# Pairwise field products: the first chunk of output takes three fields, in place of one field and then two

### Which function is being tuned?

```python
xw = jnp.einsum('bfd,de->bfe', inputs, w)          # inputs 512 x 40 x 64, w 64 x 64, float32
p = xw[:, PAIR_I, :] * inputs[:, PAIR_J, :]        # PAIR_I, PAIR_J = triu_indices(40, k=1)
return p.reshape(B, -1)                            # 512 x 49920
```

### What was edited?

The first two chunks, of one field and of two fields of tile 0, become one chunk of three fields. There are 22 chunks and 22 stores in place of 23; the later chunks hold the same fields and move by one slot in the turn. The buffers of the four slots hold 159, 160, 160 and 159 pairs in place of 159, 159, 160 and 160.

```diff
-CHUNK_FIELDS = [1, 2, 3, 3, 4, 5, 9, 14, 4, 5, 6, 8, 15, 4, 5, 6, 8, 16, 4, 5, 6, 8, 15]
+CHUNK_FIELDS = [3, 3, 3, 4, 5, 9, 14, 4, 5, 6, 8, 15, 4, 5, 6, 8, 16, 4, 5, 6, 8, 15]
 SLOTS = 4
```

### Where does the old version spend its time?

The page is one execution under the profiler, slowest core; times in us unless marked ns, Lnnn a source line. Parts: engine busy times, 40 slices in busy tenths (PEclk is TensorE's granted clock), DMA queues, the critical chain, the costliest instruction groups (busy, mean ns, idle before and its releaser), DMA issues.

```text
span 255.1 us, 1139 instructions
## 1 busy us (share of the span) xinstructions
PE 67.3 (26%) x400; PEld 50.1 (20%) x400; DVE 218.8 (86%) x156; ACT 28.3 (11%) x82; POOL 0.7 (0%) x6
## 2 busy tenths in 40 slices
PE   3899720222452205053720222503000000000000
PEld 2677510111331103032410121302000000000000
DVE  0999999999999999999999999999999999920000
ACT  3344110010310101012111010103000000000000
POOL 1000000000000000000000000000000000000000
DMA  7999999999999999999999999999999999999994
GB/s 270 451 355 416 451 433 435 441 407 467 407 457 408 456 401 479 406 429 434 448 399 460 436 438 417 415 478 413 415 453 434 422 451 424 409 479 421 413 444 197
DMA packets 4053, 107.58 MB, mean 422 GB/s; under 512 B 592, under 2 KB 592, under 8 KB 720
## 3 DMA queue, kind: packets, MB, share of 16 engines
q1 hardware_dynamic: 3888, 107.48, 98.3%
q10 hardware_dynamic: 160, 0.03, 0.1%
HBM read 5.28 MB, written 102.24 MB: 421 GB/s over the span
## 4 chain that ended last, share of the span: by engine, by line
DVE 84%; DMA 2%; issue 2%; DVEq 0%; SPq 0%
DVE products L235 84%; DMA x_sb<-x_dram 2%; DVEq L50 0%; SPq L90 0%; DVEq L228 0%
## 5 line engine op out<-in xcount | busy, mean ns | idle before, releaser
L235 DVE TENSOR_TENSOR products<-xw_sb,x_sb 128x2496 f32<-128x2496 f32 (+12 forms) x156 | 218.8, 1480 | 6.3 <-DMA x_sb<-x_dram 6.3
L137 PE MATMUL xw_ps<-w_twice,xT_sb 64*128 64x64 f32 x312 | 43.4, 430 | 103.4 <-ACT xT_sb L173 103.3
L137 PEld LDWEIGHTS xw_ps<-w_twice,xT_sb 64*128 64x128 f32 x312 | 36.9, 320 | 115.9 <-ACT xT_sb L173 111.0
L181 ACT COPY xw_sb<-xw_ps 128x256 f32<-128x256 f32 x39 | 14.7, 376 | 139.0 <-DVE products L235 128.8
L117 PE MATMUL xT_ps<-ident,x_sb 128*128 128x128 f32 x80 | 26.1, 442 | 3.6 <-DMA x_sb<-x_dram 3.6
L173 ACT COPY xT_sb<-xT_ps 128x256 f32<-128x256 f32 x40 | 15.2, 380 | 4.0 <-PE xT_ps L117 3.7
L117 PEld LDWEIGHTS xT_ps<-ident,x_sb 128*128 128x128 f32 x80 | 12.3, 209 | 7.6 <-issue 3.6
L127 PE MATMUL xw_ps<-w_twice,xT_sb 64*128 64x64 f32 x8 | 2.2, 431 | 1.5 <-DMA w_twice<-w_dram 1.5
L127 PEld LDWEIGHTS xw_ps<-w_twice,xT_sb 64*128 64x128 f32 x8 | 1.9, 320 | 2.1 <-DMA w_twice<-w_dram 1.7
L173 ACT ACT_TABLE_LOAD x1 | 1.3, 1283 | 1.9 <-issue 1.9
L189 ACT COPY xw_sb<-xw_ps 128x128 f32<-128x128 f32 x2 | 0.5, 266 | 3.1 <-PE xw_ps L127 3.1
## 6 DMA issues: line engine op xcount, KB each, us to landing
out_dram<-products SPq DMA_DIRECT2D x3, 5088.0 KB, 25.4
out_dram<-products SPq DMA_DIRECT2D x2, 5120.0 KB, 25.2
out_dram<-products SPq DMA_DIRECT2D x2, 4992.0 KB, 27.2
out_dram<-products SPq DMA_DIRECT2D x2, 4960.0 KB, 17.3
out_dram<-products SPq DMA_DIRECT2D x2, 4896.0 KB, 17.6
out_dram<-products SPq DMA_DIRECT2D x2, 4672.0 KB, 24.1
out_dram<-products SPq DMA_DIRECT2D x2, 3840.0 KB, 22.3
out_dram<-products SPq DMA_DIRECT2D x1, 4736.0 KB, 20.3
```

The costliest lines, as they stand in the source:

```text
L137: last = nc.tensor.matmul(xw_ps[g % 2][:, side, pair * dim:(pair + 1) * dim], xT_sb[d_rows, g % 2, pair, :], w_twice[d_rows, :], start=Tru ...
L181: nc.scalar.copy(xw_sb[:, g * GROUP * dim:(g + 1) * GROUP * dim].rearrange("p (pair side e) -> p side pair e", side=PAIR, e=dim), xw_ps[g ...
L235: last = nc.vector.tensor_tensor(products[slot][:, at:at + later * dim].rearrange("p (j e) -> p j e", e=dim), xw_sb[:, i * dim:(i + 1) * d ...
```

### How fast was the old version?

| what | value |
|---|---|
| time, median of 3 runs | 256.89 us (256.7 to 257.04) |
| time of the profiled execution | 256.93 us |
| its span in the trace | 255.1 us |
| VectorE busy | 218.8 us (86%) |
| TensorE matmuls busy | 67.3 us (26%) |
| ScalarE busy | 28.3 us (11%) |
| read from HBM, written to it | 5.28 MB, 102.24 MB |
| mean rate of the DMA engines | 422 GB/s |

### What happened to the run time?

Run time stayed within half a per cent, down by 0.29%.

The changed kernel takes 256.12 us (median of 10 executions, 255.91 to 256.82), against 256.89 us before (256.7 to 257.04). The ratio is 0.9971, with a 95% interval from 0.9962 to 0.998: 0.77 us, or 0.3%, faster.

A forecast was written before the change was run, and what follows sets the result against it. The output's path to memory was taken to bound the kernel. A loss of 0.1 to 0.5 us against a gain of 0.1 to 0.3 us summed to about +0.1 us, not visible: 257.0 us, between 256.3 and 257.9.

The forecast's parts named there:

- What bounds the kernel: Whole kernel: the output's path to memory bounds it, with the queue of loads and stores busy for 98.3% of the span.
- The time lost to an empty queue: At the start, between the loads running out and the first store's traffic at 15.7 us: 0.1 to 0.5 us lost.
- The step that failed: Start of the kernel before: the first store, issued at 9.11 us, is not served then; the last load lands at 16.4 us.
- The row that was misread: Kernel before, 15 to 16 us: 193 GB/s at a busy share of 0.52 looks like the last of the loads.
- One transfer less: Stores: one transfer of 128 rows and its completion less, estimated to win 0.1 to 0.3 us.
- The rival: Start: engines done loading at 14 us idle until 16 us, up to 1.5 us never made up; 258.2 us; slower: 0.27.

### Why was the prediction wrong?

The kernel was forecast at 257.0 us, the same as before. It takes 256.12 us, 0.77 us less than the 256.89 us before (ratio 0.9971, interval 0.9962 to 0.998). That lies below the range, which began at 256.3 us.

- **What bounds the kernel** was right. The transfer queue is busy for 98% of the span, and time lost in it at the start comes back in full at the end: with the first store of the changed kernel held until all loads had landed (issued at 15.4 us), its queue was empty from 15 to 16 us, 1.49 us per queue engine were idle in place of 0.43 us, and it took 257.25 us in place of 256.12 us.
- **The time lost to an empty queue**, forecast as 0.1 to 0.5 us, was right in size, with some luck. In the trace of a usual execution (256.06 us) the store is issued at 14.35 us, as forecast (14.4 us), and 0.43 us per queue engine are idle. But its first packet starts at 15.20 us and not at 15.7 us, and the loads end by 15.06 us, where they had been expected to run out at about 15.7 us: both ends of the gap were put at least half a microsecond too late.
- **The step that failed** is the sentence that the first store of the kernel before, issued at 9.11 us, "is not served then". That it is not served was right: its first packet starts at 15.75 us. It was then counted as if waiting were free, so that the sum set against the loss only 0.1 to 0.3 us for the transfer saved, and nothing for loads that run faster. The main cause of the faster kernel is that the waiting store slowed the last loads. Their packets of 20 KB took 0.906 us on average before and 0.761 us after, eight per engine, so 1.16 us. Less the 0.43 us that are now idle, 0.7 us are won, of the 0.77 us measured.
- **That it is the store's early issue**, and not the number of chunks or the slots, is shown by one line. With all 23 chunks of the kernel before kept and its first store only held back to 14.3 us, load packets took 0.762 us and the kernel 256.33 us, against 256.92 us beside it. The changed kernel with the slots of before still took 256.16 us, and the first three fields as three chunks, with the first store at 9.4 us, took 256.90 us.
- **The row that was misread.** The rate of 193 GB/s at a busy share of 0.52 from 15 to 16 us was taken for the loads running out. By the packet records the engines were busy all through that microsecond, with load packets that took up to 1.8 us in place of 0.76 us. A packet seems to be counted where it starts: in the changed kernel, with packets of normal length, the queue share from 13 to 14 us is 0.95 to 1.05; before it was 1.47. Between 10 and 20 us the kernel before shows the sign plainly: busy share 1.02, but 386 GB/s, where 20 to 240 us has 434.
- **One transfer less**, thought to be worth 0.1 to 0.3 us, was not settled. An estimate from the packet lengths gives less than 0.1 us: eight packets fewer per engine, at the 8 ns that a packet takes beyond its bytes, and one completion packet of 9 ns, are 0.07 us. The kernel before with the held store came out 0.24 us above the changed kernel once, and with the same ratio as the change (0.9971, interval 0.9955 to 0.9987) when it was run again.
- **The rival**, 258.2 us from engines that stay idle until 16 us and never make it up, describes a thing that happens, though not in the usual execution: a load that landed 0.9 us late left 1.12 us per engine idle in the changed kernel, and that execution took 256.82 us. It is about what the kernel before lost to slow loads each time (1.16 us).

What stays open is how a waiting store slows a load. It isn't the order within one queue: with the last load moved to ScalarE's queue, and the store at 9.5 us in SyncE's, the load packets still took 0.878 us and the kernel 256.65 us, and 26 of the 45 slow packets had started before the first packet of the store. The Trainium skill, page "DMA: Bandwidth & Descriptors", section "Issuing engines are not separate DMA queues", says that transfers from all issuing engines run on the same 16 engines and interleave; this run agrees: the rate of both queues from 10 to 20 us was 384 GB/s, against 386 GB/s with one queue, and the store's packets from 12.97 us on ran between load packets, which ended at 16.93 us. It isn't a fixed number of packets: with load packets of half the size about the same time was lost (1.0 us per engine, 256.83 us). And it isn't the mere presence of a store: 32 KB issued at 9.15 us, in rows of 256 bytes, left the load packets at 0.762 us. The same page of the Trainium skill, section "Two DMAs through the same engine are not ordered", says that an engine's read side and write side are separate queues, and that the moves of one queue start in order but are pipelined. A store's reads of SBUF beside the loads' writes would fit that, but no run here shows it: the store's own packets were not shorter for it (0.375 us for 9,984 bytes, the usual length).

### What carries over to other kernels?

Where transfers bound a kernel from start to end, compare the rate of the hand-over from loads to stores with that of the steady stretch, not its busy share: a queue can be fully busy and 11% slow (386 against 434 GB/s here). An early store is not free merely because it waits its turn; try to issue the first large one so that its packets arrive just as the loads run out. The best time tried here was 13.7 us, with a first chunk of two fields: 255.75 and 255.82 us (0.9963 and 0.9958 of the time before). Earlier cost slow loads, later cost an empty queue, both about one to one.

### What did the runs show of the hardware that had not been expected?

- A store of 1.2 MB that only waits makes loads of 20 KB per packet take 0.906 us in place of 0.761 us, across queues too (0.878 us); 32 KB that wait in rows of 256 bytes do not (0.762 us).
- From issue to the first packet a store took 0.85 us (14.35 to 15.20 us; 15.39 to 16.24 us), and 0.93 us where loads still ran (13.71 to 14.64 us); 1.3 us had been read from the first load.
- The 16 engines do not finish together. In the kernel before, the last store's sixteen completions came between 252.0 and 254.6 us. Three instruction fetches of 16 KB (at 23.3, 74.9 and 144.0 us, 0.96 us each) and a slow packet right behind each (1.08 us for 19,200 bytes at 24.3 us, 1.84 us for 39,680 bytes at 75.9 us) may be what puts single engines behind; the records do not name the engine, so this is not shown.
